# Mixer of a macaron block on Trainium2: x turned to tokens on partitions by DMA transposes instead of TensorE

### What does this kernel compute?

```
x = x + 0.5 * ffn(layernorm(x))           # three residual blocks of two 1024x1024 linears
x = x + mixer(layernorm(x))               # the part that changes; x is (8, 2048, 1024) in all
x = x + 0.5 * ffn(layernorm(x))

def mixer(u):
    z, xBC, dt = split(u @ W_in)          # 2048 + 2304 + 32 columns
    dt  = softplus(dt + dt_bias); A = -exp(A_log)
    xBC = silu(causal_conv4(xBC))
    x, B, C = split(xBC)                  # x: 32 heads of 64 channels
    y = ssd(x * dt, A * dt, B, C)         # chunked state space scan
    y = layernorm(y * silu(z))
    return y @ W_out
```

### What was edited?

The transposes of the 64 x units leave TensorE, and with them their place in the rotation of the four PSUM banks. SyncE's queue gets one transposing DMA for each, from the convolved x in SBUF into a buffer `xtk` of two slots in SBUF, behind the weight load five x units further on (for the last three units of a tile, behind the loads that follow). VectorE's product with dt reads this buffer in place of PSUM, and its SiLU, before it writes over a slot of convolved x, waits for the DMA in place of the transpose. Beside this, the mask that TensorE adds to the decay exponents is stored once (128 columns) and read four times through a stride of zero, and the scan's vector of ones is read from another constant.

```
 # lists of units: all ("xp", ...) entries go; so do pe_xp and its calls
-    def pe_xp(e, t, j):
-        u = ("xp", t, j)
-        pe_unit_free(e, u)
-        e.wait_ge(s["csil"], t * 18 + 3 + j)
-        src = xslot(t * 18 + 2 + j)
-        for q in range(4):
-            mm = e.transpose(out=ubank16(u)[:, q * 128:(q + 1) * 128],
-                             in_=src[:, q * 128:(q + 1) * 128], identity=idb_sb[:])
-        mm.then_inc(s["xpmm"], 1)

+        xtk = sb(mst, "xtk", [128, 2 * 512], BF16)
+    def xtok(k):
+        return xtk[:, (k % 2) * 512:(k % 2) * 512 + 512].rearrange("p (q m) -> p q m", q=4)
+    def wait_turned(e, k):
+        e.wait_ge(s["xtp%d" % (k % 2)], 16 * (k // 2 + 1))

+    def sp_turn(e, k):
+        e.wait_ge(s["csil"], (k // 16) * 18 + k % 16 + 3)
+        if k >= 2:
+            e.wait_ge(s["xdt"], k - 1)
+        e.dma_start_transpose(out=xtok(k), in_=xslot((k // 16) * 18 + 2 + k % 16)
+                              ).then_inc(s["xtp%d" % (k % 2)], 16)

 # sp_mixer
+        turns = {}
+        for k in range(64):
+            i = k % 16 + 5
+            turns.setdefault(WPOS[("in", k // 16, min(i, 17))] + max(0, i - 17), []).append(k)
         for u in MIXORDER:
...
             if u in WORDER[NWI:]:
                 sp_wi(e, u)
                 sp_cd(e, u)
+                for k in turns.get(WPOS[u], []):
+                    sp_turn(e, k)

 # dve_silu
-                e.wait_ge(s["xpmm"], tv * 16 + uv - 1)
+                wait_turned(e, tv * 16 + uv - 2)

 # dve_xdt
-        e.wait_ge(s["xpmm"], t * 16 + j + 1)
+        wait_turned(e, t * 16 + j)
...
-            in0=ubank16(("xp", t, j)).rearrange("p (q h v) -> p q h v", q=4, h=2),
+            in0=xtok(t * 16 + j).rearrange("p q (h v) -> p q h v", h=2),

 # pe_decay
-            e.matmul(out=bank(4 + h % 2), lhsT=idb_sb[:], rhs=mneg_sb[:], start=True, stop=False)
+            e.matmul(out=bank(4 + h % 2).rearrange("p (q l) -> p q l", q=4), lhsT=idb_sb[:],
+                     rhs=mneg_sb[:].unsqueeze(1).to_broadcast([128, 4, 128]),
+                     start=True, stop=False)
```

More of the change, by code:

```diff
@@ L21 @@
 NWO = 5
-NMCONST = 16 * 8
+NMCONST = 16 * 7
 SEMS = ("c_small", "c_la", "c_lb", "prep", "bmm", "bmean", "sst", "scs", "sc0", "sc1", "sc2", "sc3", "laa", "c_sm2", "q0",
@@ L32 @@
         "dtrd", "dtx", "dtf", "adt", "scan", "expa", "sdp", "spa", "elhs", "tokmm", "dg",
-        "dtt", "btmm", "btc", "gmm", "gmk", "xpmm", "xdt", "xdec", "sbc", "sgm", "stmm",
+        "dtt", "btmm", "btc", "gmm", "gmk", "xdt", "xdec", "sbc", "sgm", "stmm",
         "sadd", "zsil", "emm", "expe", "em", "offmm", "eamm", "eac", "yo", "ydmm", "ya",
@@ L36 @@
         "wof0", "wof1", "wof2", "wof3", "wocc", "wosc", "womm", "wocen", "wost0", "wost1", "oscl",
-        "asp0", "asp1", "yq", "hs", "lq", "cvmm", "xbs", "cdl0", "cdl1", "cdl2", "wo2", "wo3", "wo4")
+        "asp0", "asp1", "yq", "hs", "lq", "cvmm", "xbs", "cdl0", "cdl1", "cdl2", "xtp0", "xtp1", "wo2", "wo3", "wo4")
 def build_program():
@@ L66, in build_program @@
     trimask = din("trimask", [128, 128], BF16)
-    mneg = din("mneg", [128, 512], BF16)
+    mneg = din("mneg", [128, 128], BF16)
     onesbf = din("onesbf", [128, 128], BF16)
-    onesf = din("onesf", [128, 128])
     i96 = din("i96", [96, 64], BF16)
@@ L95, in build_program @@
     tri_sb = sb(st, "tri_sb", [128, 128], BF16)
-    mneg_sb = sb(st, "mneg_sb", [128, 512], BF16)
-    onesf_sb = sb(st, "onesf_sb", [128, 128])
+    mneg_sb = sb(st, "mneg_sb", [128, 128], BF16)
     i96_sb = sb(st, "i96_sb", [128, 64], BF16)
@@ L241, in mixer_order @@
                 order.append(("cv", 0, 1 + j))
-            if j >= 3:
-                order.append(("xp", 0, j - 3))
         order.append(("cv", 0, 17))
@@ L257, in mixer_order @@
                         order.append(("dt", n + 1, 0))
-                    if n < 4 and j >= 3:
-                        order.append(("xp", n, j - 3))
                 if n < 4:
@@ L263, in mixer_order @@
                 for j in range(13, 16):
-                    order.append(("xp", n, j))
                     if t >= 0:
@@ L558, in pe_unit_free @@
             e.wait_ge(s["gmk"], t + 1)
-        elif kind == "xp":
-            e.wait_ge(s["xdt"], t * 16 + i + 1)
         elif kind == "ea":
@@ L754, in pe_mixer @@
                 pe_conv(e, 0, 1 + j)
-            if j >= 3:
-                pe_xp(e, 0, j - 3)
             if j == 9:
@@ L779, in pe_mixer @@
                         pe_yd(e, t, j - 1)
-                    if n < 4 and j >= 3:
-                        pe_xp(e, n, j - 3)
                 if n < 4:
@@ L785, in pe_mixer @@
             if n < 4:
-                for j in range(13, 16):
-                    pe_xp(e, n, j)
+                for j in range(3):
                     if t >= 0:
-                        pe_proj(e, ("z", n, j - 13))
+                        pe_proj(e, ("z", n, j))
             if t >= 0:
@@ L1153, in dve_scan @@
                 e.wait_ge(s["spa"], 6 * t)
-        e.tensor_tensor_scan(out=acum[:, q * 128:(q + 1) * 128], data0=onesf_sb[:],
+        e.tensor_tensor_scan(out=acum[:, q * 128:(q + 1) * 128], data0=onesb_sb[:],
                              data1=dta[:, q * 128:(q + 1) * 128], initial=0.0,
@@ L1962, in sp_ffn @@
                     for dst, src in ((idb_sb[:], identb), (tri_sb[:], trimask),
-                                     (mneg_sb[:], mneg), (onesf_sb[:], onesf),
+                                     (mneg_sb[:], mneg),
                                      (i96_sb[0:96, :], i96), (cbh[:], cbias), (dtb_sb[:], dtb),
@@ L2167, in host_inputs @@
     tri = np.triu(np.ones((128, 128), np.float32)).astype(ml_dtypes.bfloat16)
-    mneg = np.tile((np.triu(np.ones((128, 128), np.float32)) - 1.0) * 30000.0, (1, 4))
+    mneg = (np.triu(np.ones((128, 128), np.float32)) - 1.0) * 30000.0
     mneg = mneg.astype(ml_dtypes.bfloat16)
     onesbf = np.ones((128, 128), dtype=ml_dtypes.bfloat16)
-    onesf = np.ones((128, 128), np.float32)
     e3 = np.tile(np.eye(32, dtype=np.float32), (3, 1))
@@ L2180, in host_inputs @@
                   cdg=cdg, cbias=cbp, dtb=dtb, alog=alog, identb=identb, trimask=tri, mneg=mneg,
-                  onesbf=onesbf, onesf=onesf, i96=i96, eind=eind, qind=qind)
+                  onesbf=onesbf, i96=i96, eind=eind, qind=qind)
     in_maps = []
```

### Where does the old version spend its time?

How to read it: one execution, slowest core, us unless ns; L and a number is a source line. 1 busy time by engine, 2 the same in 40 slices (tenths; PEclk the granted TensorE clock), 3 DMA queues, 4 the chain that set the end, 5 groups by cost and what they waited for, 6 DMA issues and landing times.

```text
span 1587.2 us, 25105 instructions; the slowest of 8 cores (1566.5 to 1587.2 us)
## 1 busy us (share of the span) xinstructions
PE 1415.7 (89%) x7283; PEld 632.4 (40%) x7283; DVE 983.4 (62%) x1305; ACT 797.7 (50%) x1153; POOL 421.8 (27%) x563
## 2 busy tenths in 40 slices
PE   2488898999798888799999999999989899999997
PEld 0033343444344433344444444444434344444443
DVE  6676665666577736757745774577386764443566
ACT  2135543445265376567626762775254646455552
POOL 0011121111132245635742573236353000000000
PEclk9599999999899999899999999999999999999999
DMA  8986788787864264232463246234625301300045
GB/s 228 269 247 169 177 188 196 197 203 206 240 219 166 96 188 147 82 111 81 116 208 112 76 137 209 90 102 139 199 91 154 119 1 53 133 1 1 1 156 189
DMA packets 95225, 226.08 MB, mean 142 GB/s; under 512 B 12740, under 2 KB 22376, under 8 KB 92872
## 3 DMA queue, kind: packets, MB, share of 16 engines
q1 hardware_dynamic: 79016, 169.17, 35.4%
q0 software_dynamic: 14336, 52.21, 12.3%
q10 hardware_dynamic: 1744, 3.11, 0.7%
HBM read 192.31 MB, written 55.18 MB: 156 GB/s over the span
## 4 chain that ended last, share of the span: by engine, by line
PE 69%; DVE 9%; DMA 8%; issue 7%; ACT 4%; POOL 2%; DVEq 0%; SPq 0%; ACTq 0%; POOLq 0%
PE ps L503 32%; PE ps L576 13%; PE ps L728 7%; DMA scb<-scd 4%; PE ps L587 3%; PE ps L698 2%; DMA qi<-wqt 2%; ACT ybuf L1417 1%; PE ps L405 1%; PE ps L649 1%; PE ps L650 1%; PE ps L411 1%; PE ps L435 1%; DMA wi<-winb 1%; PE ps L456 1%
## 5 line engine op out<-in xcount | busy, mean ns | idle before, releaser
L503 PE MATMUL ps<-hb,wbuf 128*128 128x512 bf16 x1536 | 357.4, 391 | 23.1 <-DVE hb L842 12.6
L503 PE MATMUL ps<-ybuf,wbuf 128*128 128x512 bf16 x1536 | 346.5, 382 | 20.0 <-DVE wbuf L908 14.2
L576 PE MATMUL ps<-hb,wi 128*128 128x512 bf16 x1120 | 265.3, 385 | 11.3 <-DMA wi<-winb 4.9
L503 PEld LDWEIGHTS ps<-hb,wbuf 128*128 128x128 bf16 x1536 | 150.9, 100 | 222.0 <-issue 59.2
L503 PEld LDWEIGHTS ps<-ybuf,wbuf 128*128 128x128 bf16 x1536 | 150.2, 99 | 208.6 <-issue 36.4
L1400 ACT ACTIVATE ybuf<-ps,bc_sb 128x512 bf16<-128x512 f32 x192 | 128.6, 682 | 170.6 <-PE ps L503 170.6
L991 DVE SCALAR_TENSOR_TENSOR hb<-ps,bc_sb,hb 128x512 bf16<-128x512 f32 x192 | 139.9, 747 | 92.6 <-PE ps L503 92.5
L576 PEld LDWEIGHTS ps<-hb,wi 128*128 128x128 bf16 x1120 | 109.1, 99 | 145.7 <-issue 23.3
L1417 ACT ACTIVATE ybuf<-ybuf,lnb_sb,lnw_sb 128x512 bf16<-128x512 bf16 x192 | 138.5, 800 | 0.3
L943 DVE TENSOR_TENSOR sqb<-ybuf 128x2048 bf16<-128x2048 bf16 x48 | 57.8, 1221 | 122.9 <-ACT ybuf L1400 122.9
L1691 POOL DMA_DIRECT2D wdq<-wbuf x48 | 27.5, 574 | 366.9 <-DVE wbuf L903 198.6
(11 more groups left out here) (191 smaller groups left out, 1974.5 us busy)
## 6 DMA issues: line engine op xcount, KB each, us to landing
wi<-winb SPq DMA_DIRECT2D x140, 256.0 KB, 3.1
qi<-wqt SPq DMA_DIRECT2D x48, 512.0 KB, 19.1
scb<-scd SPq DMA_DIRECT2D x40, 512.0 KB
xh<-xin SPq DMA_DIRECT2D x16, 1024.0 KB, 16.3
wo<-woutb SPq DMA_DIRECT2D x64, 256.0 KB, 3.7
wdq<-wbuf POOLq DMA_DIRECT2D x48, 256.0 KB, 8.5
wbuf<-wdq SPq DMA_DIRECT2D x48, 256.0 KB, 5.6
out<-xh POOLq DMA_DIRECT2D x10, 1024.0 KB, 6.7
```

The costliest lines, as they stand in the source:

```text
L503: mm = e.matmul(out=bank(G % 3), lhsT=wtile(call, w, dc)[:, och * 128:och * 128 + 128], rhs=hchunk(dc, t) if which == 1 else ychunk(n, dc) ...
L576: mm = e.matmul(out=ubank(u), lhsT=wslot(u)[:, dc * 128:(dc + 1) * 128], rhs=hchunk(dc, t), start=dc == 0, stop=dc == 7)
```

### How long did it take before?

| | before |
|---|---|
| time of the two runs | 1591.19 and 1751.96 us |
| profiled execution | 1589.34 us, span 1587.2 us (core 3) |
| TensorE busy | 1415.7 us (89%) |
| VectorE busy | 983.4 us (62%) |
| ScalarE busy | 797.7 us (50%) |
| GpSimd busy | 421.8 us (27%) |
| SyncE's hardware queue | 169.17 MB, 35.4% of 16 engines' span |
| weight block `wi<-winb`, 256 KB, issue to landing | 3.1 us (median of 140) |

### What was predicted before the run?

TensorE was taken as the limit of the mixer's loops (busy 93.48 of 100 us). 21 - 8 - 4 = 9 us won, with part of the waits returning, gave 1591 - 7 = 1584 us; range 1566 to 1645 us.

### What happened to the run time?

The edit cost 0.92% of the run time.

The change makes the kernel slower: 1606.91 us against 1592.25 us (medians of all executions), a ratio of 1.0092 with a 95% interval of 1.0065 to 1.0119. The forecast was 1584 us, faster. Ratios and intervals leave out executions in the disturbed state that the notes on the times before speak of, and so do the means that are given as times from here on (1606.03 us after and 1591.44 us before, for this result).

The account below looks back on a forecast made before the run.

Parts of the forecast that it names:

- its gain of 9 us: Whole mixer: 21 us won on TensorE less 8 and 4 us lost in the pass ahead of tile 0.
- its upper end: Top of the range, 1645 us; the slow case with late weight loads was put at about 1640 us.
- At most about 21 us can be won.: Mixer, TensorE limiting: 14.7 us from 64 transpose groups plus waits of 3.5 + 2.7 us, 1.3% of 1591 us.
- the 0.23 us x 16 = 3.7 us of the removed groups: TensorE's transposes: each removed group of four costs 0.23 us, 14.7 us for all 64.
- TensorE would no longer wait for the product with dt: Mixer: with the PSUM bank of the transpose groups, TensorE's waits for this product go, 3.5 + 2.7 us.
- lands in 3 to 5 us: SyncE's queue: estimated landing of each 128 KB transposing transfer; a 256 KB weight block lands in 3.1 us.
- In the loops this is hidden.: Loops of tiles 0 to 2: the product comes about 9 us after its input is ready, hiding the transfer.
- SyncE now waits for the SiLU before it may issue the next weight load: Pass ahead of tile 0: with VectorE's wait for the landing, 0.5 us for each of 16 iterations, 8 us.
- 8 + 4 us in the pass ahead of tile 0: Losses there: 8 us over 16 iterations, 4 us more where the first state product already waits 4.8 us.
- The way to the other side: Loops: transfers occupy the queue 6 us or more, weights late, about 1640 us; slower by over 2% had chance 0.30.

### Why was the prediction wrong?

The main cause of the slowdown is an order: SyncE issues DMAs one after another, and the transposing DMA, which has to wait for VectorE's SiLU, was put ahead of the next weight load. While SyncE stood at that wait, the weights behind it were not issued, and TensorE ran out of them. With the transposing DMA one x unit's weight load later in SyncE's order, and all else equal, the kernel took 1591.19 us where the kernel before took 1587.21 us in the same series: a ratio of 1.0020 (0.9983 to 1.0057) in place of the change's 1.0092 (1.0065 to 1.0119). The stretch ahead of tile 0 ("the pass") fell from 91.3 to 82.2 us (82.0 before the change).

Two terms of the forecast were mis-sized, and each alone would have turned its gain of 9 us into a loss: what TensorE's relief brings (8 us over the mixer's stretches, not 21), and what the transposing DMAs (the turning) cost (23.3 us, not 12). That the measured time still lies within the stated range is luck: its upper end stood for a queue occupied by the transfers, and that did not happen.

- **"At most about 21 us can be won."** This step failed, the first of the two. It took a TensorE busy for 93.48 of 100 us for the only limit of the loops and counted every removed cycle and wait as time. In a kernel that leaves the turning out altogether, with no transposes on TensorE and no DMA in their place, the time was 0.9964 of that before (0.9933 to 0.9995), about 6 us; summed over the mixer's stretches 8.0 us. The loops over tiles 0 and 1 took 94.4 and 95.7 us there, against 94.4 and 95.2 before: nothing. The loop over tile 2 gained 4.5 us, a little over the 0.23 us x 16 = 3.7 us of the removed groups, so there the step held.
- **What ended the waits instead.** That TensorE would no longer wait for the product with dt came true, but other waits took their place. In the loop over tile 0 of that kernel it waited 3.4 us for VectorE's sums and 2.4 us for GpSimd's copy (none and 1.6 us before). The loops that gained nothing are also those in which the granted clock fell: 0.973 and 0.976 over the loops of tiles 0 and 1 (means of the eight cores), 0.996 and 0.987 before, and 1.000 both times in the loop of tile 2. By estimate from these figures, over loops of 94 and 95 us, that is 2.2 and 1.0 us of TensorE's time at full clock.
- **Why VectorE came to be waited for.** VectorE's own work had grown in the loop over tile 0 without turning: the product with dt took 820 ns reading SBUF, 681 ns reading PSUM, and the scan for the next tile 1258 ns in place of 489 ns. Putting the scan's ones back to floats left it at 1258 ns, so the type isn't it. The traces point at GpSimd. On all eight cores, no product of the kernel before took more than 693 ns, though 290 of 512 ran beside a GpSimd instruction; after the change 96 of 512 took over 750 ns, every one beside a GpSimd instruction, and the 146 that ran beside none took at most 693 ns. Of the 128 scans 80 took over 750 ns after the change and 18 before, again every one beside a GpSimd instruction. The Trainium skill (SBUF — State Buffer, Who interferes with whom) says that a VectorE instruction with two SBUF inputs contends with a GpSimd instruction that reads SBUF. The trace agrees: the product with both operands in SBUF took up to 2122 ns on the slowest core, the one with an operand from PSUM 693 ns at most. No run took GpSimd's work away, so the cause of the growth is argued, not shown.
- **The transfer "lands in 3 to 5 us".** It was 2.5 us (median), with 1.18 us of the queue for the issue. The overestimate did no harm. The Trainium skill (VectorE: DVE Perf Modes, The three transpose paths) gives 390 ns for a 128x128 block on TensorE and 1309 ns by DMA. In this trace TensorE's groups of four such blocks stand 0.23 us ahead of the next work, much less per block, and four blocks in one DMA need 2.5 us from issue to landing, about half of four times the page's figure (5.2 us, an estimate); what is measured decides.
- **"In the loops this is hidden."** This is the second failed step: it put the cost of turning in the loops at nothing, as it looked at VectorE's wait for the landing alone. That wait was rare (13.6 us in five waits over the whole mixer). But outside the pass SyncE stood 74.7 us at the wait for a free slot and 36.6 us at that for the SiLU, and weights came late: in the loop over tile 2 and its end TensorE waited 4.3 us for them, 1.6 us without any transposing. That loop took 88.9 us with the change, 84.5 us without turning and 84.3 us with the turn one unit later. Against the kernel without turning the change lost 9.6 us outside the pass.
- **"SyncE now waits for the SiLU before it may issue the next weight load", 8 + 4 us in the pass ahead of tile 0.** This mechanism was right, and the size near: the pass lost 9.3 us, or 13.7 us against the run without turning. The turns as a pure extra, which nothing read, cost 6.2 us there (88.2 against 82.0 us); the same extra without the wait cost nothing (81.9 us, one run). The forecast blamed VectorE's wait for the landing for part of it; 8.5 of the 10.2 us that the first state product waits stand there without any turning too.
- **The way to the other side** was to be a queue occupied by the transfers. 64 transposing DMAs in the same places that wait for nothing but their own slot changed the sum of the stretches from 607.9 to 609.7 us, in one run: occupancy wasn't the danger, the wait in order was.

With the turn one unit later the kernel gains nothing over the one before (607.3 against 607.9 us in the stretches), where no turning gains 8.0 us, and the traces show where the rest goes. 4.6 us lie in the pass (82.2 against 77.6 us), where TensorE waits 4.1 us for weights and 10.5 us for the first state product (1.2 and 8.5 us without turning). 3.2 us lie at the ends of the loops, where the last turned blocks land late (6.9 us each without turning, 8.3, 7.9 and 7.7 us here); with three slots for turned blocks in the change's own order these ends took 6.9 us again. Left open is what the later place and three slots would give together, as no run has both, and whether GpSimd is what stretches VectorE's work.

### What carries over to other kernels?

A DMA that waits for a late result shares its engine's order with everything issued behind it: before a transfer with a data dependence goes into a queue of prefetches, ask when its wait is met and what stands behind it, and put it where the wait is already over; here it stood right behind a wait for the convolution whose SiLU it needed, and one place later was worth 0.7%. A busy share of 93% is not a promise that removed work comes back: price the engine that is next, and what moving an operand from PSUM to SBUF does to it, in each loop by itself.

### What was not expected of the hardware?

VectorE's product of the same shape was not faster from SBUF than from PSUM: 677 ns at its shortest against 674 ns, and 802 against 682 ns in the mean over the kernel. A transposing DMA of 128x512 bf16 among weight loads held its queue for 1.18 us and landed after 2.5 us, and 64 of them that waited for nothing but their own slot left the kernel at 1590.24 us, in one run, where it took 1590.38 us without them.
